# Both halves of a unit's sums ahead of its products on the tensor engine, and an early fetch for the first four units, in a graph network kernel

## What was changed

1. `pe_unit` issues both halves of `sums` first, and part 1 of the product behind them instead of between them.
2. The tensor `rec` lies outside the memory that the first layer uses. SP loads all four first records, and POOL gathers all four first attribute sets, before the table is written (after PE has ended the first layer), instead of one unit at a time among the rows of the table.
3. DVE clears the small tensors within the first layer norm, while it waits for ACT's square root. ACT waits for `s_ones` instead of `s_stage`.
4. In the start-up, the terms of all four units are made before the first `scaled` and `last_pair`, and `peaks(0)` and `powers(0)` come right after unit 0's scaling.

The rest of the diff declares the two semaphores and moves the declaration of `rec`.

```diff
@@ -126,6 +126,7 @@
         rank_i = rank_i.bitcast(I32)
         rec_s = rec_s.bitcast(I32).rearrange("p (t r) -> p t r", r=4)
         rank_h = sb("rank_h", [P, NT])
+        rec = sb("rec", [P, SETS, REC], I32)
         at_i = sb("at_i", [P, 1], I32)
         at_f = sb("at_f", [P, 1])
         left_f = sb("left_f", [P, 1])
@@ -455,19 +457,19 @@
             sp.dma_start(unit_recs[:, bass.ds(end + SLOT, SLOT), :], rec_w).then_inc(s_recw, 16)
             sp.wait_ge(s_recw, k * 16 + 48)
             sp.sem_inc(s_settled_sp, 1)
+            for b in range(SETS):
+                sp.dma_start(rec[:, b, :], unit_recs[:, b, :]).then_inc(s_rec[b], 16)
+            before_last = sp.value_load(levels[0:1, NT + 1:NT + 2], min_val=1, max_val=UMAX // SETS - 3)
 
             sp.wait_ge(s_x1, 1)
             sp.dma_start(table[0:NG * P, :].rearrange("(t p) f -> p t f", p=P), x1[:]).then_inc(s_tab, 16)
 
-            sp.wait_ge(s_stage, 1)
-            before_last = sp.value_load(levels[0:1, NT + 1:NT + 2], min_val=1, max_val=UMAX // SETS - 3)
-            for b in range(2):
-                sp.dma_start(rec[:, b, :], unit_recs[:, b, :]).then_inc(s_rec[b], 16)
-            def records(i, b, load):
+            def records(i, b, load, landed=False):
 
                 ahead = (b + 2) % SETS
-                sp.wait_ge(s_attr[b], i * 16 + 16)
-                sp.sem_inc(s_attr_ok, 1)
+                if not landed:
+                    sp.wait_ge(s_attr[b], i * 16 + 16)
+                    sp.sem_inc(s_attr_ok, 1)
                 sp.wait_ge(s_nbr[b], i * (16 * SLOT) + 16 * SLOT)
                 sp.sem_inc(s_nbr_ok, 1)
                 if load:
@@ -476,7 +478,12 @@
                     sp.dma_start(rec[:, ahead:ahead + 1, :], unit_recs[:, bass.ds(i * SETS + b + 2, 1), :]
                                  ).then_inc(s_rec[ahead], 16)
 
-            with sp.Fori(0, before_last) as i:
+            for b in range(SETS):
+                sp.wait_ge(s_attr[b], 16)
+                sp.sem_inc(s_attr_ok, 1)
+            for b in range(SETS):
+                records(0, b, b >= 2, True)
+            with sp.Fori(1, before_last) as i:
                 for b in range(SETS):
                     records(i, b, True)
             for b in range(SETS):
@@ -616,23 +623,36 @@
             pool.drain()
             unit_rows(pool.snap(job, min_val=1, max_val=MANY))
 
+            quads = pool.value_load(levels[0:1, NT + 2:NT + 3], min_val=2, max_val=MANY)
+
+            def gather_attr(b, u, i):
+
+                wait(s_rec[b], i * 16 + 16)
+                wait(s_attr_free, u + 1)
+                pool.indirect_dma_start(attr[:, b, :], None, edge_attr,
+                                        bass.IndirectOffsetOnAxis(ap=rec[:, b, SLOT:SLOT + 1], axis=0)
+                                        ).then_inc(s_attr[b], 16)
+
+            def gather_rows(b, u):
+
+                wait(s_scaled, u + 1)
+                wait(s_pair1_act, u + 1)
+                for j in range(SLOT):
+                    pool.indirect_dma_start(nbr[:, b, j * FEAT:(j + 1) * FEAT], None, table,
+                                            bass.IndirectOffsetOnAxis(ap=rec[:, b, j:j + 1], axis=0)
+                                            ).then_inc(s_nbr[b], 16)
+
+            pool.wait_ge(s_over, 1)
+            for b in range(SETS):
+                gather_attr(b, b, 0)
             pool.wait_ge(s_pads, 16)
             pool.wait_ge(s_tab, 16)
-            pool.wait_ge(s_stage, 1)
-            quads = pool.value_load(levels[0:1, NT + 2:NT + 3], min_val=2, max_val=MANY)
-            with pool.Fori(0, quads) as i:
+            for b in range(SETS):
+                gather_rows(b, b)
+            with pool.Fori(1, quads) as i:
                 for b in range(SETS):
-                    wait(s_rec[b], i * 16 + 16)
-                    wait(s_attr_free, i * SETS + b + 1)
-                    pool.indirect_dma_start(attr[:, b, :], None, edge_attr,
-                                            bass.IndirectOffsetOnAxis(ap=rec[:, b, SLOT:SLOT + 1], axis=0)
-                                            ).then_inc(s_attr[b], 16)
-                    wait(s_scaled, i * SETS + b + 1)
-                    wait(s_pair1_act, i * SETS + b + 1)
-                    for j in range(SLOT):
-                        pool.indirect_dma_start(nbr[:, b, j * FEAT:(j + 1) * FEAT], None, table,
-                                                bass.IndirectOffsetOnAxis(ap=rec[:, b, j:j + 1], axis=0)
-                                                ).then_inc(s_nbr[b], 16)
+                    gather_attr(b, i * SETS + b, i)
+                    gather_rows(b, i * SETS + b)
 
             for t in range(NT):
                 if t < NT - 1:
@@ -804,6 +824,7 @@
                         pe.reg_add(mid, mid, NCH)
                     pe.reg_add(plane, plane, 1)
 
+            pe.drain().then_inc(s_over, 1)
             step = pe.alloc_register("pe_step")
 
             def turn(unit, half, seen):
@@ -864,9 +885,9 @@
             def pe_unit(b, u, ahead):
 
                 sums(b % RING, 0, u)
+                sums(b % RING, 1, u)
                 if ahead > 2:
                     product((b + 3) % 2, 1, u + 3)
-                sums(b % RING, 1, u)
                 if ahead > 3:
                     turn(b % 2, 0, u + LEAD)
                 if ahead > 2:
@@ -1084,7 +1105,7 @@
                                               scale=nbr[:, held, j * FEAT + c:j * FEAT + c + 1])
                 done.then_inc(s_pair1_act, 1)
 
-            act.wait_ge(s_stage, 1)
+            act.wait_ge(s_ones, 1)
             for u in range(2):
                 high(u, u, u)
                 middle(u, u)
@@ -1094,10 +1115,12 @@
             for u in range(2):
                 high(u, u + 2, u + 2)
                 middle(u, u + 2)
+            for u in range(2):
                 last_pair(u, u, u)
                 for half in range(2):
                     turned(u, half, u + 2)
-            powers(0, 0)
+                if u == 0:
+                    powers(0, 0)
             before_last = act.value_load(levels[0:1, NT + 1:NT + 2], min_val=1, max_val=MANY)
 
             def act_unit(b, u, ahead):
@@ -1492,7 +1515,7 @@
             dve.drain()
             dve.tensor_tensor(x1[:], x1[:], xn[:], ALU.add)
 
-            def layernorm(v, squares, count):
+            def layernorm(v, squares, count, meanwhile=None):
 
                 dve.drain()
                 dve.tensor_reduce(stat[:], v[:], AX_X, ALU.add)
@@ -1506,20 +1529,26 @@
                 dve.tensor_reduce(stat[:], squares, AX_X, ALU.add)
                 dve.drain()
                 dve.tensor_scalar(stat[:], stat[:], 1.0 / FEAT, None, ALU.mult).then_inc(s_var, 1)
+                if meanwhile:
+                    meanwhile()
                 dve.wait_ge(s_std, count)
                 dve.reciprocal(stat[:], stat[:])
                 dve.drain()
                 dve.tensor_tensor(v[:], v[:], stat[:].unsqueeze(2).broadcast_to(wide), ALU.mult)
 
-            layernorm(x1, y3, 1)
+            def clear():
+
+                dve.wait_ge(s_over, 1)
+                dve.memset(terms[:, :, :, TERMS * FEAT:KROWS], 1.0).then_inc(s_ones, 1)
+                dve.memset(acc[:], 0.0)
+                dve.memset(pen[:, 0:1], -3e38)
+                dve.memset(pen[:, 1:2], 0.0)
+                dve.memset(bank[0][:], 0.0)
+
+            layernorm(x1, y3, 1, clear)
             dve.drain().then_inc(s_x1, 1)
 
-            dve.memset(terms[:, :, :, TERMS * FEAT:KROWS], 1.0)
-            dve.memset(bank[0][:], 0.0)
-            dve.memset(acc[:], 0.0)
             dve.memset(pair[:, 1, :], 1.0)
-            dve.memset(pen[:, 0:1], -3e38)
-            dve.memset(pen[:, 1:2], 0.0)
             dve.drain().then_inc(s_stage, 1)
             step = dve.alloc_register("dve_step")
 
@@ -1623,16 +1652,17 @@
                 rest_one(u, u, u)
                 rest_two(u, u)
                 dve.drain()
+            for u in range(2):
+                rest_one(u, u + 2, u + 2)
+                rest_two(u, u + 2)
+                dve.drain()
+            dve.drain().then_inc(s_attr_free, 3)
             scaled(0, 0, 0)
-            rest_one(0, 2, 2)
-            rest_two(0, 2)
             dve.drain()
+            peaks(0, 0, CH, 0, 0)
             scaled(1, 1, 1)
-            rest_one(1, 3, 3)
-            rest_two(1, 3)
-            dve.drain().then_inc(s_attr_free, 3)
             scaled(2, 2, 2)
-            peaks(0, 0, CH, 0, 0)
+            dve.drain()
             left = dve.alloc_register("dve_left")
             dve.reg_mov(step, 0)
             units = dve.alloc_register("dve_units")
```

More of the change, by code:

```diff
@@ L216, in gnn_kernel @@
         conv.close()
-        rec = sb("rec", [P, SETS, REC], I32)
         nbr = sb("nbr", [P, SETS, SLOT * FEAT])
@@ L324, in gnn_kernel @@
         s_stage = sem("s_stage")
+        s_over = sem("s_over")
+        s_ones = sem("s_ones")
         s_hi = sem("s_hi")
```

## The computation

```python
edge_index = jnp.stack([src, dst])
x = _layernorm(x + _L0_gnn_ref(x, edge_index, W1, b1, W2, b2, W3, b3), axis=-1)
x = _layernorm(x + _L1_gnn_ref(x, edge_attr_16, W_msg, b_msg, W_attn, b_attn, src, dst), axis=-1)

def _L1_gnn_ref(feat, efeat, W_msg, b_msg, W_attn, b_attn, src, dst):
    w_m = (efeat @ W_msg + b_msg).reshape(E, in_f, -1)     # 16 x 16 for each edge
    w_a = (efeat @ W_attn + b_attn).reshape(E, in_f, -1)
    h_src = feat[src][:, :, None]
    e1 = w_m * h_src
    e2 = w_a * h_src
    seg_max = jax.ops.segment_max(e2, dst, num_segments=N)
    ex = jnp.exp(e2 - seg_max[dst])
    denom = jax.ops.segment_sum(ex, dst, num_segments=N)
    attn = ex / denom[dst]
    ft = jax.ops.segment_sum(e1 * attn, dst, num_segments=N)
    return ft.sum(axis=1)
```

## Where the time went without the edit

| | before |
|---|---|
| median of 3 runs | 2584.24 us (2573.64 to 2599.27) |
| the profiled execution's own time | 2582.71 us |
| its span in the profile | 2581.0 us |
| busy: PE, DVE, ACT, POOL | 71%, 77%, 57%, 52% |
| granted clock of PE, mean | 0.899 of full |
| chain that ended last: PE, issue, DVE, DVE's sequencer, ACT | 28%, 25%, 23%, 14%, 6% |
| first `weighted` starts at | 767.5 us |

### Its profile

The page is one execution under the profiler, slowest core; times in us unless marked ns, Lnnn a source line. Parts: engine busy times, 40 slices in busy tenths (PEclk is TensorE's granted clock), DMA queues, the critical chain, the costliest instruction groups (busy, mean ns, idle before and its releaser), DMA issues.

```text
span 2581.0 us, 38167 instructions
## 1 busy us (share of the span) xinstructions
PE 1837.5 (71%) x5814; PEld 689.5 (27%) x5815; DVE 1990.6 (77%) x3249; ACT 1467.1 (57%) x5049; POOL 1344.3 (52%) x1593
## 2 busy tenths in 40 slices
PE   3666666689437777777777777777777777777755
PEld 1111111233302232323333223332233232233222
DVE  5999999731238888888877888887788888778756
ACT  5347612101137676767766667766667666667643
POOL 1424306655355665666655565655556556556540
PEclk9898988788659999999999999999989989899878
DMA  1010000000001000000000000000000000000000
GB/s 24 24 27 0 1 1 8 8 24 11 12 10 9 9 9 10 9 9 9 10 9 9 9 9 10 9 9 9 9 9 9 10 9 9 9 9 9 9 5 7
DMA packets 85438, 25.78 MB, mean 10 GB/s; under 512 B 61869, under 2 KB 82463, under 8 KB 85279
## 3 DMA queue, kind: packets, MB, share of 16 engines
q0 software_dynamic: 36672, 18.09, 5.9%
q1 hardware_dynamic: 45359, 6.52, 1.6%
q10 hardware_dynamic: 3376, 0.83, 0.2%
HBM read 22.74 MB, written 2.51 MB: 10 GB/s over the span
## 4 chain that ended last, share of the span: by engine, by line
PE 28%; issue 25%; DVE 23%; DVEq 14%; ACT 6%; another core or an unknown queue 2%; DMA 1%; ACTq 1%; SPq 0%; PEldq 0%; PEld 0%; POOLq 0%
PE pair L847 14%; DVE hot L1260 6%; ACT eo L1083 4%; DVE eo L1549 4%; PE pw L834 3%; DVE eo L1583 3%; DVEq L1568 2%; DVE eo L1592 2%; DVE top L1564 2%; PE pw L721 2%; PE pair L843 2%; PE pw L728 1%; PE pt L816 1%; PE pw L725 1%
## 5 line engine op out<-in xcount | busy, mean ns | idle before, releaser
L633 POOL DMA_INDIRECT nbr<-table,rec x928 | 947.9, 1021 | 610.6 <-ACT eo L1083 357.8
L847 PE MATMUL pair<-eo,ident 128*128 128x512 f32 x1856 | 909.4, 636 | 12.3 <-issue 7.6
L1083 ACT ACTIVATE eo<-pw,nbr 128x32 f32<-128x32 f32 x3712 | 697.5, 364 | 137.4 <-issue 119.7
L1549 DVE TENSOR_TENSOR eo<-pw,nbr 128x1024 f32 (+1 forms) x348 | 413.1, 1218 | 250.0 <-PE pw L834 106.0
L834 PE MATMUL pw<-wk,termsT 100*128 100x512 bf16 x928 | 299.7, 409 | 308.7 <-issue 223.3
L847 PEld LDWEIGHTS pair<-eo,ident 128*128 128x128 f32 x1856 | 371.8, 204 | 505.8 <-issue 490.1
L1059 ACT CAST termsT<-pt 100x512 bf16<-100x512 f32 x232 | 135.8, 585 | 278.4 <-issue 162.3
L1260 DVE TENSOR_SCALAR hot<-iota_key,near_key 128x500 bf16<-128x500 f16 x974 | 278.1, 347 | 14.1 <-issue 7.3
L1592 DVE TENSOR_TENSOR eo<-eo x232 | 272.5, 1215 | 5.7 <-ACT eo L1072 5.6
L1583 DVE TENSOR_TENSOR eo<-eo,bank (+1 forms) x116 | 265.3, 2287 | 10.7
L1072 ACT ACTIVATE eo<-eo 128x2048 f32<-128x2048 f32 x116 | 221.3, 1908 | 70.2 <-DVE eo L1583 44.6
(11 more groups left out here) (247 smaller groups left out, 1754.5 us busy)
## 6 DMA issues: line engine op xcount, KB each, us to landing
nbr<-table,rec POOLq DMA_INDIRECT x928
rec<-unit_recs SPq DMA_DIRECT2D x116, 8.0 KB
attr<-in_edge_attr_dram,rec POOLq DMA_INDIRECT x116
unit_recs<-place SPq DMA_DIRECT2D x27, 64.0 KB
shared<-key_row SPq DMA_DIRECT2D x1, 1600.0 KB, 6.4
counts<-in_dst_dram SPq DMA_DIRECT2D x1, 448.0 KB
counts<-in_src_dram SPq DMA_DIRECT2D x1, 448.0 KB
place<-in_src_dram,at_i POOLq DMA_INDIRECT x26, 2.7
```

The source lines that it names most:

```text
L633: pool.indirect_dma_start(nbr[:, b, j * FEAT:(j + 1) * FEAT], None, table, bass.IndirectOffsetOnAxis(ap=rec[:, b, j:j + 1], axis=0)).then_ ...
L847: mm = pe.matmul(total, ident[:], eo[:, ring, j * 2 * CH:(j + 1) * 2 * CH], start=False, stop=(j == SLOT - 1), skip_group_check=True)
L1083: done = act.activation(eo[:, ring, lo:lo + wide], pw[:, j - 4, c * wide:(c + 1) * wide], ACT.Copy, scale=nbr[:, held, j * FEAT + c:j * FE ...
L1549: dve.tensor_tensor(eo[:, bass.ds(ring, 1), k * 4 * CH:(k + 1) * 4 * CH] .rearrange("p r (c f) -> p (r c) f", f=2 * FEAT), pw[:, 2 * (k % ...
```

## Expected

In the attention layer, some 1770 us, DVE was taken to set the pace, with waits for PE. Order 104 us plus start-up 28 us made 132 us, so 2584 - 132 = 2452 us; predicted 2455 us, range 2395 to 2530 us.

## On the chip

Change in run time: -3.8%.

| | before | after |
|---|---|---|
| median of 4 runs | 2589.11 us (2573.64 to 2599.27) | 2507.49 us (2479.13 to 2526.92) |
| the profiled execution's own time | 2582.71 us | 2517.86 us |
| its span | 2581.0 us | 2515.8 us |
| busy: PE, DVE, ACT, POOL | 71%, 77%, 57%, 52% | 76%, 79%, 59%, 53% |
| granted clock of PE, mean | 0.899 | 0.851 |

The kernel became faster: by 81.6 us of median, and the ratio is 0.9615, 95% interval 0.9509 to 0.9721.

The account below looks back on a forecast made before the run.

Parts of the forecast that it names:

- 116 x 0.9 = 104 us: Attention layer's units: sums fill PE's idle time before part 1, so 0.9 of DVE's 1.5 us wait goes: 104 us.
- 28 us: Start-up: three units' attribute waits leave the chain, and unit 0's maximum no longer stands behind scaling of units 1 and 2.
- The other side: PE in the units: lower clock makes DVE wait about 3 us on part 1; about 2626 us; slower by over 1%: 0.05.

Follow-up runs that it names:

- the start-up alone: The kernel after with part 1 of the product back between the two halves of the sums, leaving only the start-up's changes: 2543.16 us, ratio 0.9885 to the kernel before.

## Afterwards

### Why the prediction was right, and where it was off

**The main cause.** The kernel gained 82 us by the medians, some 100 us by the ratio of 0.9615. Moving the second half of the sums ahead of part 1 of the product, alone, gave 61 us (2514.57 us against 2580.8 us, ratio 0.9762, 41 to 82 us by its interval); the start-up alone gave 30 us (2543.16 us, ratio 0.9885, 14 to 45 us). The order works because ACT's last pair, its scaling of part 3, is late: in the trace before PE idled 2.1 us on average ahead of part 1 and then had 3.6 us of sums between parts 1 and 2, so DVE found part 2 missing. The sums now fill that idle time. DVE's waits ahead of its scaling fell from 250 to 116 us in the whole trace.

**What made the last pair late** the prediction didn't ask. It is the stream of POOL's gathers. With one gather of source rows for a unit instead of eight, a last pair took 5.8 us without a gap (6.8 us before), PE in the old order idled 0.7 us on average ahead of part 1 (2.1 us before), and the old order, at 2334.13 us, was 13 us faster than the new one, at 2347.02 us. The change thus repairs a wait that the gathers cause; it doesn't make PE's order better in itself.

**The step "116 x 0.9 = 104 us"**, 0.9 us of DVE's waiting gone from each of 116 units, had the mechanism right and the size too large: 61 us measured, 0.53 us a unit. The prediction took a quiet unit and held the rest of it fixed. Such units came out as it said: part 1 was to end some 9.4 us into the unit and DVE's second third to follow without a gap; in a unit of 12.99 us, against 14.19 us before, part 1 ended after 8.9 us and the thirds had no gap. On average DVE's wait for the scaling did fall by more than the 0.9 us, from 1.84 to 0.37 us in units without a tile's start or a "remote" wait, but the units' mean length fell by only 0.74 us (14.69 to 13.95 us). The rest turned into a new wait: ACT's gaps in its last pair grew from 0.8 to 1.8 us, the last pair from 6.8 to 8.1 us, and DVE's last step on the terms waits for the cast behind it, 39.8 us in 1250 us. Why the gaps grew is open. With the last pair in 16 activations instead of 32 they were gone under the same gathers. So they hang on how many activations stand in a row or on how long the row lasts: in the trace after, the first gap of a pair came after 19 or more activations in all but one pair, 4.0 us into the pair by the median, and 16 wide ones are over after 3.4 us. The runs don't separate the two.

**The step "28 us" for the start-up**, three units' attribute waits out of the chain to the first weighted messages, was near the measured 30 us (14 to 45 us by the interval), but not for its reasons; that the two agree is luck. The chain it named, from the first gather to the first weighted messages, shortened by only 9.6 us in the trace: POOL's 32 gathers of rows follow each other from 688 to 728 us, and under them unit 0's last pair took 15.9 us (703.03 to 718.96) and DVE waited 25.43 us. The prediction priced the attribute gathers taken out of the chain and not this. Where the other 20 us or so of the start-up's gain come from is open: in the trace of the start-up alone they lie in the units, whose code is unchanged, with 21 DVE waits of 3 us or more against 30. Most of that trace's gain in the units, some 31 of 36 us, is that it holds one unit with a "remote" wait (one whose sender the trace doesn't name) and the trace before six. With one trace of each, that can be the change or chance.

**The other side**, that a denser PE is granted less clock and DVE then waits longer, came half true. The mean granted clock did fall, from 0.899 to 0.851, and the first matmuls of a unit's sums (the old accumulator) ran over 1.5 us, at a granted clock of 0.52 (1.2 GHz is 0.5), in 81 of 113 units against 21. No cost of it shows in the time under all gathers: with two of the four matmuls of the second half ahead the clock is 0.908, those slow starts are 22 of 113, and the kernel takes 2489.87 us, inside the range of the kernel after. With one gather a unit it does seem to cost: there the new order had 48 such slow starts and the old one 23, the new order was 13 us slower, and 16.4 of 19.3 us of DVE's waits for its parts lay in units with a slow start. The half clock also belonged to the old order's loss. In 31 of 113 units before, the second half of the sums behind PE's wait (2.85 us on average) took 5.3 us instead of 3.6 us, at a granted clock of 0.68 against 1.00, and there DVE waited 3.0 us for its parts, in the other 82 units 0.9 us ("remote" waits left out). One such unit before:

```profile
1569.28 0.59 PE L834 MATMUL pw<-wk,termsT 100*128 100x512 bf16 x2 [2.91 <-ACT eo L1083]
...
1570.57 4.43 PE L847 MATMUL pair<-eo,ident 128*128 128x512 f32 x6
...
1575.06 0.60 PE L834 MATMUL pw<-wk,termsT 100*128 100x512 bf16 x2
```

```profile
1575.94 1.22 DVE L1549 TENSOR_TENSOR eo<-pw,nbr 128x1024 f32 x1 [3.28 <-PE pw L834]
```

### What to carry to other kernels

When an in-order engine waits for a late partner with independent work queued behind that wait, put work ahead of it, and begin with as much as the wait is long: two of four matmuls gave the whole gain here, and kept the clock up. Ask at once why the partner is late, since the reorder hides that cause and doesn't remove it; here seven of eight gathers left out were worth another 130 to 160 us, more than the change. And time freed on one engine is not gained until the kernel as a whole has been timed: half the activations freed 4.7 us a pair (8.1 to 3.4 us) and lost 87 us against the kernel after.

### What the runs showed of the hardware

- **A stream of indirect DMAs from POOL slows engines that are not waiting for its data.** With two gathers a unit ACT's 32 short activations of 128x32 take 5.8 us. With nine gathers a unit, each 1.0 us on POOL, they run unbroken for 18 to 31 of them in most units, and then gaps come between them. In the start-up, under 32 gathers in a row, they then ran one by one:

```profile
707.40 0.29 ACT L1104 ACTIVATE eo<-pw,nbr 128x32 f32<-128x32 f32 x1 [0.35 <-issue]
708.80 0.29 ACT L1104 ACTIVATE eo<-pw,nbr 128x32 f32<-128x32 f32 x1 [1.11 <-issue]
709.51 0.29 ACT L1104 ACTIVATE eo<-pw,nbr 128x32 f32<-128x32 f32 x1 [0.43 <-issue]
710.93 0.29 ACT L1104 ACTIVATE eo<-pw,nbr 128x32 f32<-128x32 f32 x1 [1.13 <-issue]
```

  16 wide activations have no gap, and the 32 lose theirs without the gathers. What the gathers hold up is not shown. A fetch of instructions from memory it is not, as far as the trace tells: from 820 to 2390 us, where 90 of 105 last pairs after have gaps, only these two queues moved packets, and neither of the two instruction queues did (packets, MB, share):

```profile
q0 software_dynamic: 30361, 13.91, 7.8%
q1 hardware_dynamic: 15120, 0.87, 0.6%
```

- **Stalls of several engines at once.** Waits of 4 us and more on ACT, DVE and PE together end some 2.3 us after the last of 17 gathers that POOL issued in a row (four such waits of DVE in the trace after, from 982 to 2115 us, 4.5 to 5.9 us long; one of 4.8 us with 16 activations ended after 2.6 us). There were 6 units with a "remote" wait of DVE before, 8 after, 29 when ACT was made faster, and 1 with one gather a unit. The Trainium skill, "Runtime: NRT & Kernel Launch", section "Instruction fetch mechanics", says that the sequencer fetches code through a DMA queue of its own, and that a taken branch to a target out of its window waits for that fetch. The trace speaks against this for the four stalls: the two instruction queues moved 32 packets in the whole span after, but none between 813 and 2395 us, where all four lie. With ACT's last pair in 16 activations they moved none between 812 and 2460 us, and 26 such waits of DVE over 2 us lie there. What holds the engines is open.
- **PE's clock fell after sparse stretches, but not after each.** Microsecond by microsecond over units under 15 us, the mean granted clock was 0.85, 0.83, 0.83, 0.88 before in the four from 1 us ahead of the weighted messages, and 0.74, 0.68, 0.66, 0.73 after, behind a stretch in which PE was 49% to 61% busy (10 to 13 us into a unit). Such means are mixtures of units at 1.2 GHz and units at 2.4 GHz. Before, PE idled 2.25 us or more ahead of part 1 in 74 of 113 units: in 31 of them the sums behind it ran in part at 1.2 GHz, in 43 they ran at 2.4 GHz throughout.
